# Packed loads, folded biases, and two taps' position rows by TensorE transposes in a gated two-layer attention and mixture kernel

### What does this kernel compute?

```python
x = x + tanh(g_xattn[0]) * L0_xattn(layernorm(x), ctx)     # softmax attention over 154 keys
x = x + tanh(g_ffn[0])   * L0_ffn(layernorm(x))            # shared expert + top 2 of 8, 128 -> 512 -> 128, silu
x = x + tanh(g_xattn[1]) * L1_xattn(ctx, ctx, layernorm(x))
x = x + tanh(g_ffn[1])   * L1_ffn(layernorm(x))            # one of 8 matrices, chosen by logits + gumbel

# L1_xattn: 5 sampled taps per head
Qp  = q @ Wq.T + bq
off = Qp @ Woff.T + boff
loc = mod(ref + off + position, length)      # fractional positions
ix  = ((loc / (S2 - 1) * 2) * S2 - 1) / 2
i0  = floor(ix);  i1 = i0 + 1                # two neighbours, weights 1 - dx and dx
sk, sv = 0.5 * ((1 - dx) * KV[i0] + dx * KV[i1])          # zero outside the table
out = softmax(Qh . sk / sqrt(8)) @ sv @ Wo.T + bo
```

### What does the change do?

It does the following.

- Loads: of 28 load issues before, 15 stay. Context and key weights come as one array, the masks as one, all bias rows and gates as one row (spread to 128 partitions by a product with ones, piece Rw), the small matrices within `mats`.
- Front: queries and keys are made in pairs of head groups (two PSUM banks each), the queries first.
- Biases: they are added in evictions, or once ahead (piece B, on X; Y, L), instead of by one-row products in each piece. The gate goes into Wo and bo.
- G0a and G3 take X itself: the weights behind the norm are centred (`center`, `wmean`), and the reciprocal deviation is multiplied in behind the product.
- Block 1: the rows of taps 0 and 1 are written to PSUM by TensorE transposes of broadcast position columns (M) and compared there (C). Taps 2 to 4 still go through memory.
- Several awake products are dropped or moved.

```diff
-    G2a.0 O.1.0 G0b.1 Ot.1 G2b.0 G1.1.0 O.1.1 G2c.0 O.1.2 Pk.1.0 O.1.3 G1.1.1 G3a.0 Pk.1.1 G1.1.2 O.1.4 Pk.1.2
+    Pk.0.0 O.0.2 O.0.4 G0c.1 G1.0.2 O.0.3 G0d.1 M.1.0-1 C.1.0 M.1.2 C.1.1 M.1.3 C.1.2 M.1.4 C.1.3-4 G1.0.3 Pk.0.1
+    G1.0.4 Pk.0.2 N.0 Pk.0.3-4 G2a.0 G0b.1 Ot.1 G2b.0 G1.1.0 G2c.0 O.1.2 Pk.1.0 O.1.3 G1.1.1 G3a.0 Pk.1.1 G1.1.2
...
+        mapped = {NB - 1: 2}
...
             sp.dma_start(cst[:], consts).then_inc(ld_cst, 16)
-            sp.dma_start(bqkc[:].rearrange("p w g -> p (w g)"), bqk).then_inc(ld_b, 16)
-            for dst, src in ((ctxP[:, 1:1 + S2], ctxT), (Wk4[:].rearrange("p g c -> p (g c)"), wk4)):
-                sp.dma_start(dst, src).then_inc(ld_k, 16)
...
+            sp.dma_start(keys_in[:], keys).then_inc(ld_k, 16)
+            sp.dma_start(masks_in[:], masks).then_inc(ld_mask, 16)
+            sp.dma_start(rowin[:], rows).then_inc(ld_rows, 16)
             for i in range(NE // 3):
                 sp.dma_start(w1f[i][:], w1[3 * i:3 * i + 3].rearrange("e d i -> d e i")).then_inc(ld_w1[i], 16)
             sp.dma_start(M[:], mats).then_inc(ld_mats, 16)
...
+                    first = mapped.get(b, 0)
+                    for n in range(first, NK):
+                        if n == first and first:
+                            rest_rows(b, first)
                         sp.dma_start(JBM[:, b, n].rearrange("p h s -> p (h s)"), dj[b, 0, n * H:(n + 1) * H].rearrange("h s -> (h s)")
                                      .partition_broadcast(128)).then_inc(jb_in[b][n], 16)
...
         def _(pool):
+                if kind == "G3s":
+                    pool.wait_ge(x3_ready, b + 1)
+                    pool.wait_ge(wfin_ready, 1)
+                    pool.tensor_tensor(Xb[:, b], X[:, b], Wfin[:, 1], ALU.add).then_inc(xc_ready, 1)
...
         def _(pe):
             def rows_out(use, srcT, w, width=128):
                 take_misc(use)
-                pe.matmul(MISC[:, 0:width], ones_row[:], bias, start=True, stop=False)
-                pe.matmul(MISC[:, 0:width], srcT, w, start=False, stop=True).then_inc(misc_ready, 1)
+                pe.matmul(MISC[:, 0:width], srcT, w, start=True, stop=True).then_inc(misc_ready, 1)
...
-                        pe.matmul(o, valid, b_kv1, start=True, stop=False)
-                        last = pe.matmul(o, rws, Wkv1, start=False, stop=True)
+                        last = pe.matmul(MISC[:, two * 256:(two + 1) * 256], rws, Wkv1, start=True, stop=True)
...
+                elif kind == "G0a":
+                    pe.wait_ge(x2_ready, b + 1)
+                    transposed(m, X[:, b])
...
+                elif kind == "M":
+                    chunk = piece[2]
+                    pe.wait_ge(pos_ready, b + 1)
+                    pe.wait_ge(h_ready, len(ups))
+                    pe.wait_ge(down_free, len(down_at))
...
+                    o = map_bank(chunk)
+                    for i in range(8):
+                        if chunk == 2:
+                            src = posr[:, i].rearrange("p j k -> p (j k)")
+                        else:
+                            col = (0, 8, None, 16, 24)[chunk] + i
+                            src = posb[:, 0, col:col + 1].broadcast_to((128, 128))
+                        last = pe.transpose(o[:, i], src, identb[:])
+                    last.then_inc(map_ready, 1)
...
                 elif kind == "G3b":
-                    rows_out(m, t1[:], WoT, b_out1)
+                    pe.matmul(SUM[:, b * T:(b + 1) * T], X[:, b], ident, start=True, stop=False)
+                    take_misc(m)
+                    pe.matmul(MISC[:, 0:D], t1[:], WoTg[:], start=True, stop=True).then_inc(misc_ready, 1)
+                    pe.matmul(SUM[:, b * T:(b + 1) * T], WoTg[:], t1[:], start=False, stop=True).then_inc(xt_ready, 1)
                 elif kind == "G3d":
-                    pe.matmul(MISC[:, 0:D], chosenT[:], b8[:], start=True, stop=False)
-                    pe.matmul(MISC[:, 0:D], t1[:], Wsel, start=False, stop=True).then_inc(misc_ready, 1)
+                    pe.matmul(MISC[:, 0:D], t2[:], Wfin[:, 0], start=True, stop=True).then_inc(misc_ready, 1)
...
         def _(dve):
                 elif kind == "G0c":
+                    step(dve.tensor_scalar(rstds[:, b], rstd[:, b], sgn[:], None, ALU.mult))
+                    dve.wait_ge(misc_ready, m + 1)
+                    step(dve.scalar_tensor_tensor(out=p[0], in0=MISC[:, 0:HN], scalar=rstds[:, b], in1=offb[:, b],
                                                   op0=ALU.mult, op1=ALU.add))
...
+                elif kind == "C":
+                    chunk = piece[2]
+                    dst = (OHM[:, b, 0, 0:8], OHM[:, b, 0, 8:16], OHR[:, b, 0:2].rearrange("p n q s -> p (n q) s"),
+                           OHM[:, b, 1, 0:8], OHM[:, b, 1, 8:16])[chunk]
+                    key = C_KR if chunk == 2 else C_K0
+                    dve.wait_ge(map_ready, chunk + 1)
+                    dve.tensor_scalar(dst, map_bank(chunk), cst[:, key:key + 1], None, ALU.is_equal).then_inc(ohp_ready, 1)
...
                 elif kind == "G3d":
-                    add_misc(m, b, 3)
+                    dve.wait_ge(xc_ready, b + 1)
+                    dve.wait_ge(rstd_ready, stat_at["G3s", b] + 1)
+                    dve.wait_ge(misc_ready, m + 1)
+                    dve.scalar_tensor_tensor(out=X[:, b], in0=MISC[:, 0:D], scalar=rstd[:, b], in1=Xb[:, b],
+                                             op0=ALU.mult, op1=ALU.add).then_inc(misc_free, 1)
```

More of the change, by code:

```diff
@@ L72, in order, with build @@
     return pieces
[L75 to L76 removed]
+def build(nc, x, keys, masks, consts, wq4, rows, mats, w1, w2, w8, b8_src, out):
     ctx = ExitStack()
@@ L298, in _, with rest_rows @@
                 sp.dma_start(dst, src).then_inc(ld_w8, 16)
+            def rest_rows(b, first):
+                for j in range(NQ):
+                    sp.dma_start(JBR[32 * j:32 * j + 32, b, first:].rearrange("p n q s -> p (n q s)"),
+                                 dj[b, 1, j * UNQ + first * NQ:(j + 1) * UNQ].rearrange("x s -> (x s)")
+                                 .partition_broadcast(32)).then_inc(jbr_in[b], 16)
             for piece in schedule:
@@ L306, in _ @@
                     sp.wait_ge(j_out, 16 * (b + 1))
-                    for n in range(NK):
+                    first = mapped.get(b, 0)
+                    for n in range(first, NK):
+                        if n == first and first:
+                            rest_rows(b, first)
                         sp.dma_start(JBM[:, b, n].rearrange("p h s -> p (h s)"), dj[b, 0, n * H:(n + 1) * H].rearrange("h s -> (h s)")
                                      .partition_broadcast(128)).then_inc(jb_in[b][n], 16)
[L310 to L314, removed]
+                        if n == first and not first:
+                            rest_rows(b, first)
                 elif kind == "G3d":
@@ L344, in _ @@
             pool.nop().then_inc(pre_pool, 1)
-            for t, v in ((ctxP[:, 0:1], 0.0), (ctxP[:, 1 + S2:], 0.0), (VH[:], 0.0), (VT[:], 0.0)):
+            for t, v in ((VH[:], 0.0), (VT[:], 0.0)):
                 step(pool.memset(t, v))
@@ L370, in _ @@
                         step(pool.memset(t[:], v))
[L371 to L375, removed]
                     step(pool.memset(TAB[:, 1].rearrange("p a h c -> p (a h c)"), 0.0))
@@ L420, in _ @@
                 elif kind == "K":
+                    pair = (2 * b, 2 * b + 1)
                     act.wait_ge(bqkl_ready, 1)
-                    act.wait_ge(k4_ready, 1)
-                    for g in range(NG):
+                    act.wait_ge(q4_ready, 1)
+                    for g in pair:
+                        last = act.activation(nhq[:, g], query_rows(b if kind == "A0b" else 0, g), ACT.Identity, scale=cst[:, C_SQ:C_SQ + 1],
+                                              bias=bqkl[:, 0, g:g + 1])
+                    last.then_inc(nhq_ready, 1)
+                    act.wait_ge(k4_ready, b + 1)
+                    for g in pair:
                         last = act.activation(nhk[:, g], key_rows(g), ACT.Identity, scale=cst[:, C_SK:C_SK + 1],
@@ L500, in _ @@
                     act.nop().then_inc(misc_free, 1)
+                elif kind == "M" and piece[2] == 0:
+                    act.wait_ge(pos_ready, b + 1)
+                    act.activation(posr[:], posb[:, 1].rearrange("p (j x) -> p x j", j=NQ)[:, 0:2 * NQ].unsqueeze(3)
+                                   .broadcast_to((128, 2 * NQ, NQ, 32)), ACT.Identity).then_inc(posr_ready, 1)
                 elif kind == "G1":
@@ L574, in _ @@
                     awake(4)
[L575 to L576 removed]
                 elif piece == ("G0d", NB - 1):
                     awake(7)
[L579 to L586 removed]
+                elif kind == "G1" and b == NB - 1 and piece[2] >= 2:
+                    awake(2, 1)
                 elif piece == ("G3a", NB - 1):
[L588 removed]
+                    awake(4, 1)
                     pe.wait_ge(z_ready, NB)
[L590 removed]
```

(135 more changed lines are left out.)

356 lines of the change are left out of this document (190 added, 166 removed).

### Where does the old version spend its time?

How to read it: one execution, slowest core, us unless ns; L and a number is a source line. 1 busy time by engine, 2 the same in 40 slices (tenths; PEclk the granted TensorE clock), 3 DMA queues, 4 the chain that set the end, 5 groups by cost and what they waited for, 6 DMA issues and landing times.

```text
span 144.1 us, 3294 instructions; the slowest of 8 cores (137.0 to 144.1 us)
## 1 busy us (share of the span) xinstructions
PE 112.5 (78%) x1267; PEld 80.6 (56%) x1267; DVE 89.6 (62%) x285; ACT 57.2 (40%) x150; POOL 27.4 (19%) x44
## 2 busy tenths in 40 slices
PE   6695810998879969999998899769577758979343
PEld 2261400786537869899985679629173245854221
DVE  4429943959862543377677226478998289989530
ACT  3061089671207686558653654012226003140000
POOL 7580010970011311131100000020009200010010
PEclk9999995599999999999999999999999986999965
DMA  5716999990000000000000079940019992000000
GB/s 135 138 39 146 324 334 250 283 265 6 5 0 0 7 0 0 5 0 5 0 2 0 11 187 193 337 197 5 0 22 205 203 391 111 2 5 18 0 0 18
DMA packets 11816, 13.86 MB, mean 96 GB/s; under 512 B 1927, under 2 KB 8728, under 8 KB 11801
## 3 DMA queue, kind: packets, MB, share of 16 engines
q1 hardware_dynamic: 11385, 13.26, 33.3%
q10 hardware_dynamic: 416, 0.39, 0.9%
HBM read 13.44 MB, written 0.21 MB: 95 GB/s over the span
## 4 chain that ended last, share of the span: by engine, by line
issue 27%; PE 23%; DVE 18%; DMA 15%; ACT 6%; SPq 5%; POOL 3%; POOLq 0%; DVEq 0%; ACTq 0%
DMA w1f<-in_w 8%; PE DOWN L759 6%; DMA OHR<-scratch_positions 6%; PE UP L749 4%; ACT W L439 3%; DVE OHM L1080 2%; POOL rstd L340 2%; PE MISC L550 2%; POOL gt L391 1%; ACT nhq L433 1%; DMA scratch_positions<-jT 1%; DVE cx L1116 1%; DVE GV L1113 1%; SPq L283 1%; PE SUM L641 1%
## 5 line engine op out<-in xcount | busy, mean ns | idle before, releaser
L562 PE MATMUL UP<-idle_rows 128*128 128x512 bf16 x92 | 25.8, 411 | 3.7 <-DVE idle_rows L863 1.2
L485 ACT ACTIVATE hT<-UP,b1c 128x128 f32<-128x128 f32 x72 | 20.2, 373 | 8.7 <-PE UP L749 8.3
L340 POOL TENSOR_TENSOR rstd<-ve,mhalf 128x1 f32<-128x1 f32 x8 | 4.9, 609 | 79.1 <-DVE ve L821 79.1
L759 PE MATMUL DOWN<-W,hT 128*128 128x128 f32 x144 | 18.9, 280 | 0.0
L759 PEld LDWEIGHTS DOWN<-W,hT 128*128 128x128 f32 x144 | 17.1, 192 | 0.4 <-issue 0.2
L562 PEld LDWEIGHTS UP<-idle_rows 128*128 128x128 bf16 x92 | 8.8, 104 | 14.4 <-issue 2.2
L503 ACT ACTIVATE GV<-RING 128x256 f32<-128x256 f32 x10 | 6.3, 631 | 23.1 <-PE RING L789 23.1
L749 PE MATMUL UP<-xnTf,W 128*128 128x128 f16 x216 | 14.5, 219 | 0.0
L749 PEld LDWEIGHTS UP<-xnTf,W 128*128 128x128 f16 x216 | 13.1, 98 | 0.6 <-issue 0.2
L786 PEld LDWEIGHTS RING<-TAB,OHM 128*128 128x128 f16 x320 | 9.3, 97 | 6.8 <-issue 4.1
L786 PE MATMUL RING<-TAB,OHM 128*128 128x32 f16 x320 | 9.6, 177 | 4.2 <-issue 2.6
(11 more groups left out here) (227 smaller groups left out, 205.8 us busy)
## 6 DMA issues: line engine op xcount, KB each, us to landing
OHM<-scratch_positions SPq DMA_DIRECT2D x10, 512.0 KB, 9.1
w1f<-in_w SPq DMA_DIRECT2D x3, 768.0 KB, 13.8
W<-in_w SPq DMA_DIRECT2D x3, 768.0 KB, 11.1
OHR<-scratch_positions SPq DMA_DIRECT2D x8, 160.0 KB, 6.8
W<-in_w SPq DMA_DIRECT2D x1, 512.0 KB
M<-in_mats SPq DMA_DIRECT2D x1, 440.5 KB
Wq<-in_wq ACTq DMA_DIRECT2D x1, 256.0 KB, 4.6
Wk<-in_wk SPq DMA_DIRECT2D x1, 256.0 KB, 4.8
```

Source lines behind the costliest of these rows:

```text
L340: pool.tensor_tensor(rstd[:, b], ve[:, b], mhalf[:], ALU.pow).then_inc(rstd_ready, 1)
L485: last = act.activation(hT[:, i % HSLOTS, chunk], UP[:, i % 2, chunk], ACT.Silu, scale=1.0 / W1SCALE, bias=b1c[:, piece[2] * NC + c:piece[ ...
L562: pe.matmul(UP[:, bank], idle_rows[:, 0:128], idle_rows[:], start=True, stop=True)
L759: last = pe.matmul(o, hT[:, i % HSLOTS, c * T:(c + 1) * T], W2[:, e, c, :], start=(c == 0), stop=(c == NC - 1))
```

### How long did it take before?

| | |
|---|---|
| median of 3 runs | 145.7 us (144.46 to 146.29) |
| profiled execution, its own time | 145.84 us |
| its span, slowest core (7) | 144.1 us; cores 137.0 to 144.1 |
| mean granted TensorE clock of core 7 | 0.944 of full speed |
| busy: TensorE / weight loads / VectorE / ScalarE / GpSimd | 112.5 / 80.6 / 89.6 / 57.2 / 27.4 us |
| chain of waits, largest shares | issue 27%, PE 23%, DVE 18%, DMA 15% |

### Did it help?

The edit cost 4.0% of the run time.

The changed kernel takes 151.06 us (median of 4 runs, 150.48 to 152.77) against 145.34 us before (4 runs): ratio 1.040, 95% interval 1.030 to 1.050. It is slower; 135.0 us was forecast.

The account below looks back on a forecast made before the run. Bound in turn by loads, TensorE in the feed-forward middle, then a serial chain over VectorE, memory and TensorE from the second block's positions. 3.3 + 2.5 + 1.5 + 3.3 = 10.6 us gained, hence 135.0 us, range 131.5 to 139.5.

Parts of the forecast that it names:

- The earlier expert weights: Start: the first expert-weight load is issued 3.8 us earlier, at 2.57 us instead of 6.40; counted as 3.3 us gained.
- a lower clock only as a danger behind the compares: First block's tail: delayed by the compares, with TensorE idling into its lower clock behind them; part of the 149 us case.
- TensorE time saved in the middle: Feed-forward middle: folding biases removes one-row products, about 3.5 us of TensorE, less 0.5 us for folding weights; counted 2.5 us.
- the 0.5 us that the sum took for folding weights: Middle: TensorE time added for folding weights, taken off the about 3.5 us saved by removing one-row products.
- a pair of one-row products: Table building: a pair takes 0.69 us; four pairs plus smaller ones on either block's path make about 3.5 us of TensorE.
- Block 1's positions and taps: Second block: positions about 1.7 us earlier; five PSUM compares, 6 to 7 us, replace two compares and two waits; net 1.5 us.
- the bound of 1.4: Second block's taps: each PSUM compare of 1,024 elements takes at most 1.4 us, from 0.69 us for 512.
- The tail: End: normalising after the product brings the last addition 2.9 us earlier, the folded output bias 0.4 us more; 3.3 us together.
- The way to slower that was named: Whole kernel: early load no sooner because DMA engines are busy, compares delay block 0's tail, TensorE clock falls; 149 us, slower 0.03.

### Why was the prediction wrong?

The kernel became slower, 151.06 us against 145.34, because small work that prepares the folding was put in line ahead of work on the path. The forecast sum gave this preparation 0.5 us. TensorE and VectorE take their pieces in order, so a small product that waits, or runs, holds up everything behind it.

One part is the spreading of the bias rows to 128 partitions by one-row products ahead of the keys: 1.65 us of TensorE on the two cores that had the full clock, 2.9 to 3.2 us on the other six. With these rows brought by one broadcast load instead, the kernel took 147.47 us (1.016 of the kernel before, from 1.040). The other part is the folding of the offset weights between the first two expert products, and the lengths ahead of block 0's positions. With these two as well moved into waits for GpSimd, it took 143.9 us against 146.05 before, and all four of its runs were faster than any of the changed kernel. So the two parts together are the loss. Which of them is larger is not settled: the ratios give about 3.5 and 4.5 us, the median core of the profiled executions 5.5 and 2.7. That the rest of the change is a gain of some 2 us over the kernel before is likely, but four runs do not show it.

- **The earlier expert weights, forecast 3.3 us.** This step failed, twice. The load was issued 3.9 us earlier, at 2.48, and landed 3.7 us earlier, at 11.1 instead of 14.8 us on the median core. But the wait was priced from the slowest core, where the data landed at 18.55; the median core began to split the weights at 14.8, with the attention scores not far ahead of it (14.4). And the price of the spreading was left out of the sum, though the change names it: the row maxima of block 0's scores (block 0 is the first 128 queries) came 3.1 us later. With the rows by load they came 0.9 us earlier than in the kernel before (20.5 against 21.4), and the larger load had put off the weights to 13.0 us.
- **TensorE's clock in the front, not in the sum.** The sum saw a lower clock only as a danger behind the compares. It was there in the front, too: the same one-row products started 0.83 us apart at a granted clock of 1.00 and 1.61 us apart at 0.50. The two cores that had the full clock for them began the scores at 14.2 and 14.6 us, about as in the kernel before (14.4), the others at 16.1 to 17.8. No run changed the clock alone.
- **TensorE time saved in the middle, forecast 2.5 us.** The size was right and the place was wrong. With the two pieces in GpSimd's waits, the last expert product ends at 85.2 instead of 88.0 us, 2.8 earlier. But block 1 (the other 128 queries) leaves the mixture at 90.8 against 90.9. VectorE must compare block 0's remainder rows before it can weigh the last experts, and these rows come back from memory at 88.3 in both: VectorE waited for them on six of the eight cores before, and on all eight with the pieces moved. There the end of the middle is set by block 0's positions and their way through memory, not by TensorE. In the changed kernel as given, the 0.5 us that the sum took for folding weights was too little: the second expert product followed the first by 4.9 instead of 2.7 us, and the lengths held TensorE another 1.1 us. So the positions came late, and block 1 left the mixture 7.7 us later, of which 3.1 came from the front. (What the forecast calls a pair of one-row products is one product, which the profile shows in two parts.)
- **Block 1's positions and taps, forecast 1.5 us net.** The positions did come 1.4 us nearer to the end of the mixture (7.9 instead of 9.3 us). The five compares by which VectorE turns the rows of two sampled taps into one-hot matrices cost 0.7 us each, half of the bound of 1.4, which had been scaled from a 32-bit row of another operation, with two inputs. (With that bound, and 0.75 us for each of the two compares saved, the forecast's own terms give 0 to 1 us, not 1.5.) Still the step from positions to last score grew from 25.6 to 28.5 us. The compares stand ahead of block 0's scores on VectorE, the early taps wait for nothing but VectorE anyway, and TensorE idles and then runs at half clock. With all taps by memory and the old idle products, the step was 26.3 us. With the rows by load and the two pieces in waits, the same swap made it 27.0 instead of 28.0 us and moved the time by only 0.4 us. How much of the step is the clock and how much the order was not tried apart.
- **The tail, forecast 3.3 us.** This held: from the last score to the last addition it takes 9.3 instead of 12.5 us.
- **The way to slower that was named** had the early load without effect because the DMA engines are busy, the compares late and the clock low, 149 us. The compares were late and the clock was low, but the load did land earlier, and the main cause, the preparation in line on the path, was not named.

The compares bear out the Trainium skill: "VectorE: DVE Perf Modes", section "Why PSUM operands drop a tier", says a PSUM operand can still run at double rate with 16-bit data and at single rate with fp32. Here the compare of 1,024 bf16 elements from PSUM took 0.74 us, as long as that of 2,048 bf16 elements from SBUF (0.75 us). What the page says of fp32 is not tested here.

### What carries over to other kernels?

Work that folds something away has a place of its own in every engine's order: price it there, by what stands behind it and at the clock that stretch has, and put it under a wait that exists already. Read a wait on the median core, not only on the slowest one, before it is counted as a gain. And before counting saved time of a busy engine, ask what the stage's end waits for; here it was a round trip through memory that started 11 us earlier.

### What did the runs show of the hardware?

A VectorE copy of 4 elements in 32 partitions took 0.15 us on the kernel before and 1.04 us on the changed kernel's core 7, where GpSimd's part of the weight split now falls on it. Timeline of the changed kernel, core 7:

```profile
32.34 1.15 POOL L359 TENSOR_TENSOR W<-w1f,W 128x512 f16<-128x512 f32 x1
32.48 1.04 DVE L1034 COPY VT<-cst 32x4 f32<-32x4 f32 x1
```

and of the kernel before, core 7:

```profile
33.20 0.15 DVE L912 COPY VT<-cst 32x4 f32<-32x4 f32 x1
```

The copy ends with the GpSimd instruction, at 33.5 us. The Trainium skill, "GPSIMD Engine Reference", section "1. Specifications", lists among the engine's data that its memory interfaces are shared with VectorE, with contention for some forms of VectorE's instructions; the trace agrees, and the price here is 0.9 us for one tiny copy. Cores 0, 2, 5 and 6 have one such copy of 1.05 or 1.06 us under the same GpSimd operation. Under another operation of that split, TENSOR_SCALAR, two copies on core 7 took 0.15 us.

One-row fp32 products of 434 columns, which the profile shows in two parts each, started 0.83 us apart on core 0 of the changed kernel (8.00 and 8.83 us, granted clock 1.00) and 1.61 us apart on core 1 (9.83 and 11.44 us, granted clock 0.50). The Trainium skill, "FP8 and Floating Point Precision", section "TensorE Precision Notes", counts four passes for true fp32; 434 columns, four times, at 2.4 GHz are 0.72 us, as an estimate. The trace at the full clock comes near it. A contraction over one row saves nothing: on core 1 a column took 3.7 ns (434 in 1.61 us), and 3.9 ns in the keys' products over 128 rows (two of 154 columns from 13.02 to 14.21 us). On core 2 the profile gives a granted clock of 1.00 for this stretch, though the products took as long as on core 1; there the durations are the surer sign.
